# A fused GNN and Mamba kernel: ScalarE fills two kinds of banks that TensorE only adds to, and VectorE gets a third product buffer

**Trace summary.** The page is one execution under the profiler, slowest core; times in us unless marked ns, Lnnn a source line. Parts: engine busy times, 40 slices in busy tenths (PEclk is TensorE's granted clock), DMA queues, the critical chain, the costliest instruction groups (busy, mean ns, idle before and its releaser), DMA issues.

```text
span 4161.8 us, 60224 instructions
## 1 busy us (share of the span) xinstructions
PE 3598.5 (86%) x21344; PEld 2459.2 (59%) x21344; DVE 3594.7 (86%) x2597; ACT 2867.3 (69%) x6883; POOL 3565.7 (86%) x1707
## 2 busy tenths in 40 slices
PE   6788889998888988889999888899988899988864
PEld 3565556666555666556666655666655566665532
DVE  2168999999899998898899999999889999989998
ACT  2367777767777777777676777777677767677764
POOL 0079998899998899998889999888999988989998
PEclk9999999999999999998999999999999999999976
DMA  2034443443444343444344434434344434434442
GB/s 102 13 88 108 105 110 86 101 110 99 105 103 105 83 113 92 107 105 107 84 105 107 102 100 106 105 82 116 90 110 105 108 84 105 107 101 102 102 113 58
DMA packets 404303, 409.32 MB, mean 98 GB/s; under 512 B 42238, under 2 KB 390655, under 8 KB 403489
## 3 DMA queue, kind: packets, MB, share of 16 engines
q1 hardware_dynamic: 404000, 405.48, 38.7%
HBM read 320.38 MB, written 76.55 MB: 95 GB/s over the span
## 4 chain that ended last, share of the span: by engine, by line
PE 67%; ACT 11%; DVE 7%; DMA 5%; POOL 4%; issue 4%; SPq 1%; DVEq 0%; POOLq 0%; ACTq 0%
PE gb L479 22%; PE pb L574 10%; PE yp L637 9%; PE pb L547 6%; PE yp L651 5%; DMA xin<-in_x 5%; PE pb L597 3%; POOL dbu L1067 3%; PE yp L626 3%; ACT dA L853 2%; PE pb L609 2%; DVE dA L992 2%; ACT tz L755 2%; DVE hc L1002 2%; PE gb L509 2%
## 5 line engine op out<-in xcount | busy, mean ns | idle before, releaser
L1067 POOL TENSOR_TENSOR dbu<-du,bc 128x1024 f32<-128x1024 f32 x1024 | 2401.1, 2361 | 315.5 <-DVE hs L992 153.9
L853 ACT ACTIVATE dA<-d,par 128x256 f32<-128x256 f32 x4096 | 1703.5, 467 | 345.0 <-DVE hc L1002 312.1
L992 DVE TENSOR_TENSOR_SCAN dA<-dA,dbu 128x1024 f32<-128x1024 f32 x672 | 1536.3, 2286 | 31.5 <-ACT dA L853 31.5
L1002 DVE TENSOR_TENSOR hc<-dA,bc 128x1024 f32<-128x1024 f32 x672 | 820.6, 1221 | 58.2 <-PE yp L637 40.5
L1084 POOL TENSOR_TENSOR hs<-hs,bc 128x1024 f32<-128x1024 f32 x352 | 830.7, 2360 | 3.3 <-DVE hs L992 3.3
L992 DVE TENSOR_TENSOR_SCAN hs<-dA,dbu 128x1024 f32<-128x1024 f32 x352 | 803.0, 2281 | 21.3 <-ACT dA L853 21.3
L547 PE MATMUL pb<-xnT,win 128*128 128x256 f32 x1536 | 458.6, 432 | 87.2 <-issue 79.4
L574 PE MATMUL pb<-u_sb,cw 128*128 128x256 f32 (+3 forms) x2048 | 477.6, 379 | 19.3 <-ACT u_sb L804 18.8
L637 PE MATMUL yp<-hc,ksum 128*32 128x256 f32 x5376 | 440.0, 410 | 7.2 <-DVE hc L1002 7.2
L574 PEld LDWEIGHTS pb<-u_sb,cw 128*128 128x128 f32 x2048 | 371.9, 190 | 91.0 <-ACT u_sb L804 36.2
L547 PEld LDWEIGHTS pb<-xnT,win 128*128 128x128 f32 x1536 | 302.3, 215 | 195.1 <-issue 135.3
(11 more groups left out here) (148 smaller groups left out, 4684.6 us busy)
## 6 DMA issues: line engine op xcount, KB each, us to landing
du<-du_rows SPq DMA_DIRECT2D x1024, 128.0 KB, 3.2
d<-d_rows SPq DMA_DIRECT2D x1024, 128.0 KB, 2.8
bc<-bc_rows SPq DMA_DIRECT2D x256, 128.0 KB, 2.9
d_rows<-delta SPq DMA_DIRECT2D x32, 768.0 KB, 3.8
du_rows<-du SPq DMA_DIRECT2D x32, 768.0 KB, 6.6
xin<-in_x SPq DMA_DIRECT2D x32, 256.0 KB, 7.1
x1b<-x SPq DMA_DIRECT2D x32, 256.0 KB, 2.3
du_rows<-du SPq DMA_DIRECT2D x32, 256.0 KB, 2.1
```

Of the source, the lines that this page charges most:

```text
L853: last = fn(dA[:, n % 2, r, :], d4[:, qt % 2, c % CQ * R + r, :], ACT.Exp, scale=col("alog", n * R + r))
L992: nc.vector.tensor_tensor_scan(dst, a, dbu[:, dbu_slot(g, n), :, :].rearrange("p s w -> p (s w)"), 0.0, ALU.mult, ALU.add).then_inc(scanne ...
L1002: tt(hc[:, hc_slot(g, n), :, :], dA[:, n % 2, :, :], bc[:, g.par, 1, q, :].unsqueeze(1).to_broadcast([P, R, W]), ALU.mult).then_inc(hc_don ...
L1067: tt(dbu[:, dbu_slot(g, n), :, :], du4[:, qt % 2, c % CQ * R:c % CQ * R + R, :], bc[:, g.par, 0, q, :].unsqueeze(1).to_broadcast([P, R, W] ...
```

**Timings so far.**

| what | value |
|---|---|
| median of 3 runs | 4158.54 us (4157.85 to 4160.38) |
| the profiled execution | 4163.73 us, span 4161.8 us |
| PE busy | 3598.5 us (86%) |
| PEld busy | 2459.2 us (59%) |
| DVE busy | 3594.7 us (86%) |
| ACT busy | 2867.3 us (69%) |
| POOL busy | 3565.7 us (86%) |
| mean granted TensorE clock | 0.93 |

**Reference program.**

```python
h = x                                     # 3 rounds, per batch row
a = adj @ h                               # twice the same matrix
z = sigmoid(lin(av, w3) + lin(h, u3)); r = sigmoid(lin(av, w4) + lin(h, u3))
hv = tanh(lin(av, w5) + lin(r * h, u5));  h = (1 - z) * h + z * hv
...
h = x @ W_fc1.T + b_fc1                   # fused on chip with W_in
u, z = split(h @ W_in.T)                  # 1024 channels each
u = silu(sum(u_pad[:, k:k + L] * conv_w[:, k] for k in range(4)) + conv_b)
dt, B, C = split(u @ W_xproj.T);  delta = softplus(dt @ W_dt.T + b_dt)
h_t = exp(delta_t * A) * h_(t-1) + (delta_t * u_t) * B_t     # 16 states a channel
y_t = sum_s(h_t * C_t) + u_t * D          # u * D is the skip term
y = y * silu(z);  out = y @ W_out.T, then W_fc2
```

**Patch.** For u, ScalarE copies the projection out with its bias (ub), and then writes into the same bank the newest tap with its bias (tapb); TensorE adds the three older taps. ScalarE also writes the skip term into each yp bank before TensorE's sums. The matmuls that did this and their constant rows go. VectorE's product buffer hc has three slots in place of two. Places are now told in half steps (h = 2n is ahead of the step's scan work, h = 2n + 1 behind it); nearly all stay, but the output's matmuls stand in steps 2, 2, 3, 3, 5, 5, 6, 7 in place of 2, 2, 3, 5, 5, 8, 9, 9, and ACT_ADD in step 9 in place of 10. At the start of the program the conv_b rows and 16 diagonals go, and 32 matmuls of one column make ub.

```diff
-DBU, HS, HC = 3, 3, 2
+DBU, HS, HC = 3, 3, 3
+PE_OUT = (5, 5, 7, 7, 11, 11, 13, 15)
+ACT_ADD = 18
+ACT_SKIP = (1, 19, 34, 50)
...
             def in_proj(bank, first):
                 for i in range(2):
                     e = (first + i) * P
                     for f in range(F):
-                        mm(bank[:, i, :], win[:, f, e:e + P], xnT[:, f, :],
-                           start=(i == 0 and f == 0), stop=False, skip_group_check=True)
-                    last = mm(bank[:, i, :], cub[:, e:e + P], ones[:, :],
-                              start=False, stop=True, skip_group_check=True)
+                        last = mm(bank[:, i, :], win[:, f, e:e + P], xnT[:, f, :],
+                                  start=(i == 0 and f == 0), stop=(first < C and f == F - 1), skip_group_check=True)
+                    if first >= C:
+                        last = mm(bank[:, i, :], cub[:, e - DI:e - DI + P], ones[:, :],
+                                  start=False, stop=True, skip_group_check=True)
...
-                        for k in reversed(range(TAPS)):
+                        for k in reversed(range(TAPS - 1)):
...
-                            mm(o, cw[:, c * TAPS + k, :], u, start=(i == 0 and j == 0), stop=False,
-                               skip_group_check=True)
-                        e = 2 * DI + c * P
-                        last = mm(pb[:, i, :], cub[:, e:e + P], ones[:, :],
-                                  start=False, stop=True, skip_group_check=True)
+                            last = mm(o, cw[:, c, k, :], u, start=False, stop=(k == 0), skip_group_check=True)
...
-                    for k in range(2):
-                        mm(bank[:, k, :], dg[:, c + k, :], u2[:, g.par, c + k, :], start=(k == 0), stop=False,
-                           skip_group_check=True)
+                    pe.wait_ge(skipped, NU * g.n + p + 1)
...
-                    fn(u_sb[:, :, :], pb[:, :, :], ACT.Copy).then_inc(u_kept, 1)
+                    for i in range(2):
+                        c = 2 * p + i
+                        fn(u_sb[:, i, :], pb[:, i, :], ACT.Identity, bias=ub[:, c:c + 1])
+                    for i in range(2):
+                        c = 2 * p + i
+                        last = fn(pb[:, i, :], pb[:, i, :], ACT.Identity, bias=tapb[:, c:c + 1],
+                                  scale=col("convw", c * TAPS + TAPS - 1))
+                    last.then_inc(u_kept, 1)
...
+            def skip(g, p):
+                if p == 0:
+                    act.wait_ge(z_done, NU * g.n + NU)
+                if p == 1:
+                    wait(act, out_added, g.n)
+                wait(act, y_gated, NU * g.n + p - 1)
+                for i in range(2):
+                    last = fn(yp[:, p % 2, i, :], u2[:, g.par, 2 * p + i, :], ACT.Copy, scale=col("dskip", 2 * p + i))
+                last.then_inc(skipped, 1)
```

More of the change, by code:

```diff
@@ L40 @@
 GU = 2 + 5 * ROUNDS
[L43 to L62, removed]
+ACT_SQUARES = 1
+ACT_NORM = 7
+PE_T0 = 6
+ACT_T0 = 7
+PE_A = (10, 26, 42)
+ACT_A = (11, 27, 43)
+PE_ZG = (16, 32, 48)
+ACT_ZG = (17, 33, 49)
+PE_R = (17, 33, 49)
+ACT_R = (19, 35, 51)
+DVE_R = (18, 35, 50)
+PE_HV = (20, 36, 52)
+ACT_HV = (23, 39, 55)
+DVE_DIFF = (23, 39, 55)
+DVE_GATED = (23, 39, 55)
+DVE_H = (23, 39, 55)
+PE_T = (24, 40, 56)
+ACT_T = (25, 41)
+ACT_X1 = 59
+POOL_RSTD = (1, 59)
+ACT_NORM2 = 61
+PE_TURN2 = 62
+ACT_TURN2 = 63
+PE_U = (0, 8, 18, 24)
+ACT_U = (1, 9, 19, 25)
+PE_TAPS = (2, 10, 20, 26)
+ACT_UT = (5, 13, 23, 29)
+DVE_U = (6, 15, 24, 31)
+PE_X = 35
+ACT_X = 35
+PE_DT = (39, 41, 43, 45)
+ACT_DT = (39, 41, 43, 45)
+ACT_EXP = (41, 43, 45, 47)
+ACT_LN = 51
+POOL_DELTA = (51, 53, 57, 59)
+POOL_DU = (51, 53, 57, 59)
+DVE_CAP = (55, 59)
+PE_Z = (53, 55, 59, 61)
+ACT_ZT = (55, 57, 61, 63)
+DVE_Z = (55, 57, 61, 63)
+PE_OUT = (5, 5, 7, 7, 11, 11, 13, 15)
+ACT_ADD = 18
+DVE_Y = (20, 37, 53, 69)
+SUM_NEXT = ()
+ACT_SKIP = (1, 19, 34, 50)
 ON_DVE = (0, 1, 3, 5, 6, 7, 9, 10, 12, 13, 15, 16, 18, 20, 21, 23, 25, 26, 27, 28, 29)
 ON_POOL = tuple(n for n in range(STEPS) if n not in ON_DVE)
-LATE_C = (1, 3, 6, 9, 10, 12, 16, 20, 21, 23, 25)
 N_DVE, N_POOL = len(ON_DVE), len(ON_POOL)
-DBU, HS, HC = 3, 3, 2
+DBU, HS, HC = 3, 3, 3
 AHEAD = DBU - 1
@@ L155, in build @@
         ones = sb("ones", [P, W], BF16)
-        cub = sb("cub", [P, 3 * DI], BF16)
+        cub = sb("cub", [P, DI], BF16)
+        ub = sb("ub", [P, C])
+        tapb = sb("tapb", [P, C])
         bf2 = sb("bf2", [96, D], BF16)
@@ L216, in build @@
         s_fused = sem("s_fused")
+        s_ub = sem("s_ub")
+        s_tapb = sem("s_tapb")
         s_kept = sem("s_kept")
@@ L274, in build @@
         summed = sem("summed")
+        skipped = sem("skipped")
         y_gated = sem("y_gated")
@@ L307, in build @@
         N_WF = C // 2
[L308 to L318, removed]
+        N_CU = DI // 512
+        N_SPLIT = 1 + N_CU
+        AT_WIN = [at[k] // 2 for k in range(ROUNDS)
+                  for at in (PE_A, PE_ZG, PE_R, PE_HV, PE_T)][3:3 + N_WIN] + [PE_HV[2] // 2]
+        AT_WF = [18 + i for i in range(N_WF)]
+        AT_DIAG = 2
         def win_bank(use):
@@ L461, in fused_win @@
                         for n in range(N_CU):
-                            last = mm(o[term(n), :], col("bfc1", k), win_raw[k][:, n * 512:(n + 1) * 512],
+                            last = mm(o[term(n), :], col("bfc1", k), win_raw[k][:, DI + n * 512:DI + (n + 1) * 512],
                                       start=(k == 0), stop=(k == M4 - 1), skip_group_check=True)
+                    last.then_inc(s_fused, 1)
+                    for c in range(C):
+                        for k in range(M4):
+                            last = mm(ub_bank[:, c:c + 1], win_raw[k][:, c * P:(c + 1) * P], col("bfc1", k),
+                                      start=(c == 0 and k == 0), stop=(k == M4 - 1), skip_group_check=True)
                 last.then_inc(s_fused, 1)
@@ L498, in gnn @@
                     turn_in().then_inc(gnn_mm, 1)
-                if n == AT_TURN2:
+                if h in PE_A:
+                    k = PE_A.index(h)
+                    bank(1 + 5 * k)
+                    for f in range(F):
+                        for b in range(GB):
+                            last = mm(gb[:, f, b * L:(b + 1) * L], h_tok[:, b, f * P:(f + 1) * P],
+                                      adj_sb[:, :], start=True, stop=True, skip_group_check=True)
+                    last.then_inc(gnn_mm, 1)
+                if h in PE_ZG:
+                    k = PE_ZG.index(h)
+                    bank(2 + 5 * k)
+                    gates(w3s, a_sb, True, False)
+                    gates(u3, hT, False, True).then_inc(gnn_mm, 1)
+                if h in PE_R:
+                    k = PE_R.index(h)
+                    bank(3 + 5 * k)
+                    gates(w43, a_sb, False, True).then_inc(gnn_mm, 1)
+                if h in PE_HV:
+                    k = PE_HV.index(h)
+                    bank(4 + 5 * k)
+                    gates(w5s, a_sb, True, False)
+                    gates(u5h, tr, False, True).then_inc(gnn_mm, 1)
+                if h in PE_T:
+                    k = PE_T.index(h)
+                    bank(5 + 5 * k)
+                    gt = gb[:, :, :].rearrange("p a w -> p (a w)")
+                    if k == ROUNDS - 1:
+                        mm(gt, ident[:, :], xin[:, g.par, :, :].rearrange("p b d -> p (b d)"),
+                           start=True, stop=False, skip_group_check=True)
+                    for b in range(GB):
+                        for f in range(F):
+                            o = gt[:, b * D + f * P:b * D + (f + 1) * P]
+                            state = hT[:, f, b * L:(b + 1) * L]
+                            if k == ROUNDS - 1:
+                                last = mm(o, state, ident[:, :], start=False, stop=True, skip_group_check=True)
+                            else:
+                                last = nc.tensor.transpose(o, state, ident[:, :])
+                    last.then_inc(gnn_mm, 1)
+                if h == PE_TURN2:
                     pe.wait_ge(normed, 2 * g.n + 2)
@@ L502, in gnn @@
                     turn_in().then_inc(gnn_mm, 1)
[L503 to L541, removed]
             def in_proj(bank, first):
@@ L649, in out_part @@
                            start=(i == 0), stop=False, skip_group_check=True)
-                for c in range(c0, c0 + GB * C // len(AT_OUT)):
+                for c in range(c0, c0 + GB * C // len(PE_OUT)):
                     last = mm(bank[:, b, :], sz2[:, g.par, c, b * L:(b + 1) * L], wf[:, c, :],
                               start=False, stop=False, skip_group_check=True)
-                if part == len(AT_OUT) - 1:
+                if part == len(PE_OUT) - 1:
                     pe.wait_ge(x1_saved, 16 * g.n + 16)
@@ L658, in out_part, with half_step, sums @@
                        start=False, stop=True, skip_group_check=True).then_inc(out_mm, 1)
+            def half_step(gn, pr, tl, h):
```

(162 more changed lines are left out.)

149 lines of the change are left out of this document (48 added, 101 removed).

**Outcome.** The kernel now needs 4.4% more time.

The changed kernel took 4345.42 us (4335.85 to 4348.48, four runs) against 4159.46 us, a ratio of 1.0443 (95% interval 1.0425 to 1.0461). The prediction was 4062 us, faster.

The account below looks back on a forecast made before the run. PE, DVE and POOL share the bound, each busy 86%, with the in-order TensorE stream most often last. From 4158 us, less 160 recovered idle, plus 64 waiting for dA: about 4062 us, range 3985 to 4150.

Parts of the forecast that it names:

- TensorE's saving: Skip matmuls, newest tap, conv and u constants leave PE: some 12.5 us a group, 400 us of busy time.
- ScalarE's lumps ahead of dA: Added work in lumps of 0.9 to 1.8 us delays the scan: 2 us a group charged, 64 us.
- ScalarE's added busy time: Skip writes and u operations add about 8 us a group, to 90 of some 123; on average ScalarE just has room.
- The rival: ScalarE paces: 6 us a group on dA waits, 5 us PE relief, about 4190 us; slower by over 0.2%: 0.13.
- The relief that was hoped for: DVE and POOL regain idle time, mainly DVE's wait for the graph network's tanh: 5 us a group, 160 us.
- the third buffer: The third hc buffer takes away the small waits of hc for the sums; no separate size given.

Follow-up runs that it names:

- The skip alone: Against the kernel before: new places, third hc slot and ScalarE's skip, with u's taps and constants left on TensorE; 4294.33 us, ratio 1.0321.
- the u half alone: Changed kernel with the skip's diagonal matmuls back on TensorE; u's newest tap and biases stay on ScalarE; 4281.36 us, 1.0285 against the kernel before.

**Why the prediction was wrong.**

The forecast was 4062 us and faster; the kernel took 4345 us, 186 us slower than before. Two things that it did not price make nearly all of that. With the output's matmuls put back in their old steps, and with zero-weight matmuls in two of the idle stretches of TensorE, the changed kernel took 4184 us against 4162 before (ratio 1.0051, 1.0034 to 1.0068), though TensorE did more and ScalarE the same as in the changed kernel. Putting back the places alone gave 4276 us (70 us less than 4345); the zero-weight matmuls on top gave another 92 us.

- **The step that failed first: the new places of the output's matmuls and of the add in the engines' orders were taken to cost nothing.** The prediction summed the removed and the added operations, and left the reordering out. The kernel before with only the output's matmuls and the add moved (four of the eight parts, from step 5 to 3 and from 8, 9 and 9 to 5, 6 and 7) took 4259 us, 97 us more. The last parts came to stand ahead of the graph network's gates of step 8 in TensorE's order. The gate for r began 2.4 us later against the scan, and VectorE, whose operation on r stands ahead of the step's product with C, idled 2.83 us in place of 0.40 for its tanh. The interval of step 9 went from 4.57 to 6.84 us there, and to 7.13 in the changed kernel. That the matmuls and not the add (0.6 us on ScalarE) did it is read from the trace: ScalarE had idled 2.34 us for TensorE's gates ahead of the add, and the gate for r ended just ahead of its tanh. The add was not moved alone.
- **The second: TensorE's saving was counted too large, and as time to be had back.** The sum took 12.5 us a group, 400 us in all, off TensorE, and 160 us of that as gain. TensorE's busy time fell by 70 us. Part of the miss is in the rows: a group's busy time counts each burst to its end, though the next one has begun. Taken from the start of one row to the start of the next at full clock, a bank's sixteen taps and two constants held TensorE 3.83 us before and the twelve taps 2.75, four skip instructions 0.9 and the projection's two constants 0.17; that is about 8.6 us a group, an estimate of 275 us. Most of the rest goes with the lower clock: from 900 to 3900 us its mean was 0.89 in place of 0.94, and TensorE was busy 176 ns for one instruction in place of 166. The taps of u now wait for ScalarE's in-place write, four operations in place of one and in step 0 two skip writes ahead of them. TensorE idled 2.21 us ahead of the taps of step 1 in place of 0.62, and its granted clock over them was 0.50 (1.2 GHz) in place of 1.00 (2.4 GHz), so that twelve tap instructions took 5.41 us where eighteen instructions had taken 3.9. The clock was at that level in both kernels over the projection just before (0.50 and 0.51); in the kernel before it was back at 1.00 for the taps, in the changed one the idle stretch came first. ScalarE, in order, idled 2.32 us for the taps with the next dA behind it. The zero-weight matmuls in that gap brought the clock over the taps back to 1.00 and the taps to 2.82 us. The Trainium skill, TensorE: Matmul & The Clock Gate, Part 1, says of that engine that "the default state is throttled, and activity releases the throttle"; the trace agrees, with useless activity releasing it.
- **The mechanism that the prediction did name, ScalarE's lumps ahead of dA, was right, and its size not far off.** It charged 2 us a group of new waiting of VectorE's scan for dA, the decay that ScalarE makes for each step. In the changed kernel VectorE waited 208 us for dA (128.1 and 80.3) where it waited 53 before, 4.9 us a group more, but the waits for the slow taps and projection are in that. With places and clock repaired it was 181 us, 4.0 us a group more, and 1.55 of that is no lump: the add had been put back ahead of the dA of step 10, where it had stood behind it, and ScalarE waited 1.63 us there for the last output matmul. About 2.5 us a group are left, most of it in step 1 (1.75 us). ScalarE's added busy time was forecast at 8 us a group and measured 7.1 (3093.7 less 2867.3 us, over 32). The forecast had it end at 90 of 123 us a group, but 90 is what it was before (2867.3 over 32); the changed kernel has 97.
- **The rival was told with the right sign but the wrong reason in the main.** ScalarE as the pacer, at 4190 us, is close to what was left (4184 us) after the two other causes were taken out. That is luck in part: it took 6 us a group of waiting for dA against 5 of relief, and the runs showed 4.0 and 3.1. It does not reach 4345.
- **The relief that was hoped for is real but small.** In the kernel with both repairs, VectorE waits 172.6 us for the tanh of r (187.7 before), 57.4 for that of the candidate state (82.5 before), 4.8 for TensorE's sums ahead of the gating of y (23.2 before), and not at all for those ahead of hc, its product with C (40.5 before). That is 99 us together, 3.1 us a group where the prediction took 5. The last of these is in line with the third buffer: with two buffers and the new places it had grown to 100.3 us. The third buffer was not run alone.

The costs don't simply add. The places cost 97 us in the kernel before with two buffers, and their return gave 70 us in the changed one, though that kernel has some 50 us of new waiting in step 10. The zero-weight matmuls gave 66 us with the new places and 92 with the old. The skip alone and the u half alone, both with the new places and three buffers, took 4294 and 4281 us, 35 and 22 us over the places alone; together they cost 86. The traces show where they add, and where not: step 1 takes 0.7 us more with the skip, 1.1 with the u half and 1.8 with both, while step 9 takes 8.95 us with the skip alone and 7.13 with the u half alone and with both. Why the skip alone is the worst there stays open. Which of the two filled stretches gives more, whether a larger share would come back with the remaining gaps filled, and what the zero-weight matmuls would do in the kernel before, was not run; so not all of their 92 us need be a repair of what the change broke.

**What to carry to other kernels.**

Work taken off an in-order engine is a gain only if its stream gets shorter where others wait for it. Here what was left had to wait for the engine that took the work over, TensorE idled once more while its clock was low, and what was left cost up to double (0.45 us an instruction in place of 0.22). Compare, for each moved operation, what it now stands ahead of: nine float32 matmuls a group moved two or three steps earlier, with the add, cost 97 us, and the add put ahead of one dA instead of behind it held the scan up by 1.55 us a group. When a change carries "only" a reordering beside its main idea, price it by itself, and run it by itself first.

**What the runs showed that was not expected.**

- Ten matmuls a group with zero weights made the changed kernel 66 us faster (4345 to 4280 us), and 92 us faster with the old places (4276 to 4184 us).
- The granted clock over the taps of step 1, in one group of each kernel, and what TensorE did before. In the changed kernel it was 0.50, after 0.50 over the projection and an idle stretch of 2.21 us. With the old places it was 0.63, behind an idle stretch of 2.80 us in which it had still been 0.98, so there it did fall. In the kernel before it was 1.00, behind an idle stretch of 0.62 us. With the old places and the zero-weight matmuls it was 1.00, behind 1.99 us of those matmuls and 0.92 us of idle time.
- An in-place operation of ScalarE from PSUM to PSUM with a scale and a bias from SBUF took 541 ns for 128 x 256, where one from PSUM to SBUF with a bias alone took 467 ns. Which of the two differences costs the 74 ns was not separated.
- The kernel with the old places had a lower mean clock (0.894) than the one with the new places alone (0.921), and yet nearly the same time (4276 and 4259 us): the mean clock alone does not rank kernels.
